# A fused attention and mixture-of-experts block: head squares computed by ScalarE, one pair of PSUM banks for the scores, gate and up for all tokens in two banks of their own

## The diff under test

The square of each q/k tile is now always an ACT instruction that reads the SBUF copy qk; it has two buffers, and POOL's square is gone. The scores have one pair of banks, S, so that each half of a head's scores waits for the tanh of the half before. The two banks set free, GA and GB, take gate and up of a feed-forward tile for all 512 tokens; M7 no longer holds them, and gate activation and products are one instruction each for 512 tokens, not two for 256. On PE gate and up come once a slot, after the q/k projection, and the second half of the scores comes after the v projection; on ACT the copy of the transposed attention output comes after the first exponential of the next head. The last feature stage, after all heads, alternates between S and GA/GB in place of S[0] and S[1].

```diff
-        sq = sb("sq", [P, 2 * GW])
+        sq = sb("sq", [P, 2, 2 * GW])
...
-        th = sqT[:, 0:SEQ // 2]
-        ga_ = sqT[:, SEQ // 2:SEQ]
+        th = sqT[:, :]
...
-        S = [ps(f"S{i}", [P, 2, SEQ]) for i in range(2)]
+        S = ps("S0", [P, 2, SEQ])
         O = ps("O", [P, SEQ])
         ACC = ps("ACC", [P, SEQ])
         M6 = ps("M6", [P, SEQ])
         M7 = ps("M7", [P, SEQ])
+        GA = ps("GA", [P, SEQ])
+        GB = ps("GB", [P, SEQ])
...
# POOL
-                        if act_squares(b):
-                            pool.wait_ge(sqa_d, a + 1)
-                        else:
-                            hold(pool, ss_rdy, a)
-                            nc.gpsimd.tensor_tensor(sq[:], qk[:, par, t].rearrange("p r n -> p (r n)"),
-                                                    qk[:, par, t].rearrange("p r n -> p (r n)"),
-                                                    ALU.mult).then_inc(sq_d, 1)
-                            pool.wait_ge(sq_d, a + 1 - SQUARES_ACT)
+                        pool.wait_ge(sqa_d, a + 1)
...
# ACT
-                        nc.scalar.activation(pr[:, k, 2 * u:2 * u + 2, :], S[u][:], ACT.Tanh,
+                        nc.scalar.activation(pr[:, k, 2 * u:2 * u + 2, :], S[:], ACT.Tanh,
...
-                    gate(b, tile, 0)
...
-                        if isinstance(b, int) and a < SQUARES_ACT:
-                            if a:
-                                act.wait_ge(ss_rdy, a)
-                            nc.scalar.activation(sq[:], proj_banks(b)[0][:], ACT.Square).then_inc(sqa_d, 1)
...
-                    if tile:
-                        gate(b, tile, 1)
                     tanh(b, h, 0)
+                    gate(b, tile)
                     if live(b, h, 8):
 
                         g, a = (h + 8) % HEADS // GH, s + 8
@@ -570,8 +552,14 @@
                         nc.scalar.activation(Vh[:, i, GH * g:GH * g + GH, 0:DH],
                                              proj_banks(b)[1][:, 0:GW].rearrange("p (h d) -> p h d", d=DH), ACT.Copy,
                                              scale=rV[:, i:i + 1]).then_inc(v_ev, 1)
-                    if tile == 0:
-                        gate(b, tile, 1)
+                    if live(b, h, 12):
+
+                        par, a = ((h + 12) // GH) % 2, s + 12
+                        act.wait_ge(qk_ev, a + 1)
+                        if a >= 2:
+                            act.wait_ge(ss_rdy, a - 1)
+                        nc.scalar.activation(sq[:, a % 2], qk[:, par, i].rearrange("p r n -> p (r n)"),
+                                             ACT.Square).then_inc(sqa_d, 1)
                     tanh(b, h, 1)
                     if h == 7 and batch(b + 1):
 
@@ -580,14 +568,6 @@
                         act.wait_ge(hQ_rdy, b + 2)
                         for part in range(2):
                             nc.scalar.activation(hV[part][:], hQ[part][:], ACT.Copy).then_inc(hV_rdy, 1)
-                    j = (h - 3) // 2
-                    if h % 2 and live(b, h, -3):
-
-                        n = PAIRS * b + j
-                        act.wait_ge(ot_ps, n + 1)
-                        if j == 0 and not first(b, 1):
-                            act.wait_ge(wo_ps, b)
-                        nc.scalar.activation(OT[:, j % PAIRS, :], M7[:], ACT.Copy).then_inc(ot_rdy, 1)
                     if batch(c) and h == 5:
                         act.wait_ge(lg_ps, b)
                         nc.scalar.activation(ACC[:, 0:NT * E], ACC[:, 0:NT * E], ACT.Exp,
@@ -596,15 +576,23 @@
                         exponential(b, h + 1, 0)
                     else:
                         exponential(b + 1, 0, 0)
-
-                def gate(b, tile, a):
+                    j = (h - 3) // 2
+                    if h % 2 and live(b, h, -3):
+
+                        n = PAIRS * b + j
+                        act.wait_ge(ot_ps, n + 1)
+                        if j == 0 and not first(b, 1):
+                            act.wait_ge(wo_ps, b)
+                        nc.scalar.activation(OT[:, j % PAIRS, :], M7[:], ACT.Copy).then_inc(ot_rdy, 1)
+
+                def gate(b, tile):
 
                     if batch(b - 1) and 0 <= tile < NJ:
-                        n = 2 * NJ * (b - 1) + 2 * tile + a
-                        act.wait_ge(gu_ps, n + 1)
-                        if not isinstance(b, int) or n:
+                        n = NJ * (b - 1) + tile
+                        act.wait_ge(g_ps, n + 1)
+                        if n:
                             act.wait_ge(gu_rd, n)
-                        nc.scalar.activation(th, M7[:, 0:SEQ // 2], ACT.Tanh, scale=0.5).then_inc(th_d, 1)
+                        nc.scalar.activation(th, GA[:], ACT.Tanh, scale=0.5).then_inc(th_d, 1)
...
# PE
-                    if not isinstance(b, int) or s >= 1:
-                        pe.wait_ge(tanh_d, 2 * (s - 1) + u + 1)
+                    if s + u:
+                        pe.wait_ge(tanh_d, 2 * s + u)
                     r = k % RING
                     for a in range(2):
                         ks = slice((2 * u + a) * P, (2 * u + a + 1) * P)
-                        mm(S[u][:, a, :], QK[:, 1, r, ks], QK[:, 0, r, :], start=True, stop=False)
-                        last = mm(S[u][:, a, :], KS[:, r, ks], QK[:, 0, r, :], start=False, stop=True)
+                        mm(S[:, a, :], QK[:, 1, r, ks], QK[:, 0, r, :], start=True, stop=False)
+                        last = mm(S[:, a, :], KS[:, r, ks], QK[:, 0, r, :], start=False, stop=True)
...
-                    if ffn and h % 2:
-                        gate_up(b, tile, 0)
...
-                    if ffn and tile:
-                        gate_up(b, tile, 1)
-                    if live(b, h, 1):
-                        scores(b, h, 1)
+                    if ffn:
+                        gate_up(b, tile)
                     if live(b, h, 8):
 
                         g = (h + 8) % HEADS // GH
@@ -745,12 +727,12 @@
                                 pe.wait_ge(v_evac, s + 8)
                         elif live(b, h, 12):
                             pe.wait_ge(qk_ev, s + 13)
-                            if isinstance(b, int) and s + 12 < SQUARES_ACT:
-                                pe.wait_ge(sqa_d, s + 13)
                         elif live(b, h, 5):
                             pe.wait_ge(t_ev, s + 6)
                         mm3(proj_banks(b)[1][:, 0:GW], part(hV, slice(i * P, (i + 1) * P)),
                             part(wqkv_sb, g, slice(2 * GW, 3 * GW))).then_inc(v_ps, 1)
+                    if live(b, h, 1):
+                        scores(b, h, 1)
...
-                    elif batch(c) and h == FFN0:
-                        pe.wait_ge(gu_rd, 2 * NJ * c + 2)
...
-                def gate_up(b, tile, a):
+                def gate_up(b, tile):
                     c = b - 1
                     w = NJ - 1 if tile == 0 else tile - 1
-                    h = FFN0 + tile
-                    n = 2 * NJ * c + 2 * tile + a
-                    if a == 1:
+                    n = NJ * c + tile
+                    if n:
                         pe.wait_ge(gu_rd, n)
-                    elif tile == 0:
+                    if tile == 0:
                         if first(c):
                             pe.wait_ge(w_rdy, GROUPS + 2)
                             pe.wait_ge(ld_wd, 16)
                         pe.wait_ge(h2_hi, b)
                         pe.wait_ge(h2_split, b)
-                        if live(b, h, -4):
-                            pe.wait_ge(ot_rdy, PAIRS * b + 2)
-                    else:
-
-                        if tile == 1:
-                            pe.wait_ge(gu_rd, n)
-                        else:
-                            pe.wait_ge(hj_rdy, (NJ - 1) * c + tile - 1)
-                        if h % 2 == 0 and live(b, h, -4):
-                            pe.wait_ge(ot_rdy, PAIRS * b + (h - 4) // 2 + 1)
-                    q = slice(a * SEQ // 2, (a + 1) * SEQ // 2)
-                    mm3(M7[:, 0:SEQ // 2], part(wg_sb, w), part(h2, q))
-                    mm3(M7[:, SEQ // 2:SEQ], part(wu_sb, w), part(h2, q)).then_inc(gu_ps, 1)
+                    mm3(GA[:], part(wg_sb, w), part(h2)).then_inc(g_ps, 1)
+                    mm3(GB[:], part(wu_sb, w), part(h2)).then_inc(u_ps, 1)
...
                 def spread(b, tile):
-                    c = b - 1
-                    pe.wait_ge(gu_rd, 2 * NJ * c + 2 * tile + 2)
+                    c, h = b - 1, FFN0 + tile
                     if tile == 1:
                         pe.wait_ge(cT_rdy, b)
+                    else:
+                        pe.wait_ge(hj_rdy, (NJ - 1) * c + tile - 1)
+                    if live(b, h, -4) and h % 2 == 0:
+                        pe.wait_ge(ot_rdy, PAIRS * b + (h - 4) // 2 + 1)
                     mm(M7[:], expand[:, tile - 1, :], cT_sb[:], start=True, stop=True).then_inc(cb_ps, 1)
...
# DVE
-                    if ffn:
-                        hidden(b, tile, 0)
```

(59 more changed lines are left out.)

## What the kernel has to compute

```python
def _L0_attn_ref(tokens, norm_w, Wq, Wkv, Wo, q_gamma, k_gamma):
    x = _rmsnorm(tokens, norm_w)
    q = x @ Wq
    k, v = jnp.split(x @ Wkv, 2, axis=-1)
    q, k, v = (split(q), split(k), split(v))          # 16 heads of 64
    q = _head_rmsnorm(q, q_gamma)                     # x / norm(x) * (gamma + 1) * 8
    k = _head_rmsnorm(k, k_gamma)
    sim = jnp.einsum('bhid,bhjd->bhij', q, k)
    sim = jnp.tanh(sim / SOFTCLAMP) * SOFTCLAMP * DIM_HEAD ** (-0.5)
    attn = jax.nn.softmax(sim, axis=-1)
    out = jnp.einsum('bhij,bhjd->bhid', attn, v)
    return out.transpose(0, 2, 1, 3).reshape(b, n, HEADS * DIM_HEAD) @ Wo
...
def _moe_forward(...):
    tidx, tw = _route(x, router_weight, e_bias)       # 4 of 16 experts per token
    g = jnp.einsum('th,eih->tei', x, gate_w)
    u = jnp.einsum('th,eih->tei', x, up_w)
    yo = jnp.einsum('tei,ehi->teh', jax.nn.silu(g) * u, down_w)
    combine = jnp.zeros((T, E)).at[jnp.arange(T)[:, None], tidx].add(tw)
    return jnp.einsum('te,teh->th', combine, yo) + _mlp(x, sh_gate_w, sh_up_w, sh_down_w)
...
h = _layernorm(x) * (1 + ca) + sa
x = x + ga * _L0_attn_ref(h, ...)
h = _layernorm(x) * (1 + cb) + sb
x = x + gb * _L0_ffn_ref(h, ...)
```

## Where the time went without the edit

| | |
|---|---|
| time, median of 3 runs (range) | 1272.75 us (1271.61 to 1275.71) |
| the profiled execution: its time, its span | 1273.69 us, 1271.9 us |
| PE busy | 1019.0 us (80%) |
| POOL busy | 1055.6 us (83%) |
| DVE busy | 923.0 us (73%) |
| ACT busy | 888.2 us (70%) |
| PE weight loads busy | 721.3 us (57%) |

### Profiler output for the unedited kernel

One profiled execution on the slowest core, in us unless ns is written; L12 is line 12 of the kernel. 1 busy time (PEld: TensorE's weight loads), 2 busy tenths in 40 slices (PEclk: granted clock), 3 DMA queues, 4 the chain that ended last, 5 costly groups with the idle time before them and its releaser, 6 DMA issues. The chain is left out here.

```text
span 1271.9 us, 27415 instructions
## 1 busy us (share of the span) xinstructions
PE 1019.0 (80%) x10662; PEld 721.3 (57%) x10662; DVE 923.0 (73%) x2029; ACT 888.2 (70%) x1268; POOL 1055.6 (83%) x774
## 2 busy tenths in 40 slices
PE   2467777878898798878898798978898798978767
PEld 2245555556665566556665566656665566655544
DVE  4755566677877878787877878787877877776646
ACT  1368787677778777777778777777778777776511
POOL 2578898899999999999999999999999999993200
PEclk9978898889999999989999999989999999989979
DMA  5001000100010000100010000100010000100000
GB/s 184 0 18 26 18 18 18 34 18 18 2 43 18 18 19 18 44 18 18 2 42 19 19 18 18 43 18 18 2 34 18 18 18 19 34 18 18 1 17 9
DMA packets 19649, 30.16 MB, mean 24 GB/s; under 512 B 2112, under 2 KB 14400, under 8 KB 19392
## 3 DMA queue, kind: packets, MB, share of 16 engines
q1 hardware_dynamic: 19520, 28.40, 8.2%
HBM read 9.52 MB, written 2.10 MB: 9 GB/s over the span
## 5 line engine op out<-in xcount | busy, mean ns | idle before, releaser
L1081 DVE TENSOR_TENSOR pl<-pr,ph 128x2048 f16<-128x2048 f32 x128 | 345.4, 2698 | 14.9 <-POOL ph L442 14.4
L442 POOL TENSOR_SCALAR ph<-pr 128x2048 f16<-128x2048 f32 x128 | 243.3, 1901 | 81.2 <-ACT pr L493 81.2
L493 ACT ACTIVATE pr<-pr 128x1024 f32<-128x1024 f32 x256 | 270.8, 1058 | 0.0
L484 ACT ACTIVATE pr<-S 128x1024 f32<-128x1024 f32 x256 | 261.4, 1024 | 0.4 <-PE S L649 0.4
L665 PE MATMUL O<-Vh,ph 128*128 128x65 f16 x2048 | 214.1, 199 | 4.3 <-DVE O_sb L1094 4.3
L466 POOL TENSOR_SCALAR qks<-qk 128x512 f16<-128x512 f32 x128 | 207.5, 1621 | 11.2
L666 PE MATMUL O<-Vl,ph 128*128 128x64 f16 x2048 | 213.4, 198 | 0.0
L667 PE MATMUL O<-Vh,pl 128*128 128x65 f16 x2048 | 213.2, 199 | 0.0
L648 PE MATMUL S<-QK 128*128 128x512 f16 x512 | 201.9, 394 | 3.5 <-DMA KS<-QK 3.5
L665 PEld LDWEIGHTS O<-Vh,ph 128*128 128x128 f16 x2048 | 195.3, 101 | 9.3 <-issue 4.3
L649 PE MATMUL S<-QK,KS 128*128 128x512 f16 x512 | 199.4, 389 | 0.0
(11 more groups left out here) (206 smaller groups left out, 2214.2 us busy)
## 6 DMA issues: line engine op xcount, KB each, us to landing
KS<-QK SPq DMA_DIRECT2D x64, 256.0 KB, 3.7
x_in<-in_x SPq DMA_DIRECT2D x8, 256.0 KB, 3.0
x<-in_x SPq DMA_DIRECT2D x8, 256.0 KB, 3.4
out<-hb SPq DMA_DIRECT2D x8, 256.0 KB, 2.8
pr<-in_wqkv SPq DMA_DIRECT2D x1, 1536.0 KB, 9.1
OT<-in_wg SPq DMA_DIRECT2D x1, 576.0 KB, 11.2
OT<-in_wu SPq DMA_DIRECT2D x1, 576.0 KB, 12.1
wd_sb<-in_wd SPq DMA_DIRECT2D x1, 576.0 KB, 13.0
```

Source lines behind the costliest of these rows:

```text
L442: nc.gpsimd.tensor_scalar(ph[:, h % 2].rearrange("p a q -> p (a q)"), pr[:, h % 2].rearrange("p a q -> p (a q)"), 1.0, 0.0, ALU.mult, ALU. ...
L484: nc.scalar.activation(pr[:, k, 2 * u:2 * u + 2, :], S[u][:], ACT.Tanh, scale=QSCALE * QSCALE / SOFTCLAMP).then_inc(tanh_d, 1)
L493: nc.scalar.activation(half, half, ACT.Exp, scale=SOFTCLAMP * DH ** -0.5).then_inc(exp_d, 1)
L1081: V.tensor_tensor(pl[:, h % 2], pr[:, h % 2], ph[:, h % 2], ALU.subtract).then_inc(plo_rdy, 1)
```

## Measured

The kernel now needs 3.3% less time.

| | before | after |
|---|---|---|
| time, median (range) | 1272.26 us (1271.61 to 1275.71) | 1231.13 us (1230.35 to 1231.39) |
| ratio after to before, 95% interval | | 0.967 (0.9652 to 0.9689) |
| span of the profiled execution | 1271.9 us | 1229.7 us |
| PE, DVE, ACT, POOL busy | 1019.0, 923.0, 888.2, 1055.6 us | 999.8, 888.8, 927.7, 857.8 us |

What follows compares the result with a forecast made beforehand. POOL, 95% busy, was taken to bound some 107 heads, and PE after the change: 107 x (8.93 - 8.3) = 67 us, plus a few us in the first batch, gives 1203 us, 1170 to 1245 in 8 of 10.

Steps and rivals of the forecast that it cites:

- The square leaves POOL: POOL, each head: the change takes off 1.57 us of POOL's 8.48 us, leaving about 6.9 us.
- The first batch gains a few us: First batch, where PE waited for ACT's squares: a gain of a few us.
- The main term: 107 heads, from about 190 to 1145 us: each goes from 8.93 to 8.3 us, a gain of 67 us.
- the small term: The few us to be gained in the first batch, where PE waited for ACT's squares.
- The square costs ACT about 0.60 us a head: ACT, each head: 6.9 us of work plus about 0.60 us of square, less 0.1 us for gates: about 7.4 us.
- POOL bounds all heads from 190 to 1145 us: Kernel before, some 107 of 128 heads: POOL, busy 121.5 us of 128 (95%), bounds these stretches.
- One pair of score banks fits easily: Scores and tanh: each half waits for the tanh before; 4 to 4.5 us in all, well inside a head.
- The new order: PE's order: no cost given; the V projection's 25.6 us wait over 57 heads mostly vanishes in nine heads of sixteen.
- PE becomes the bound: After the change PE, in order, bounds each head: 7.8 us of work and 0.5 us of waits, about 8.3 us.
- Gate and up in banks of their own remove ACT's wait for M7: ACT's gate: its first half no longer waits for M7, 44.1 us over 57 heads, 0.8 us a head.

## Afterwards

### Why the prediction was right in its direction and too high in its gain

The forecast was 1203 us, in 1170 to 1245; the time is 1231.1 us. The gain comes from what was done to the squares: from the 28th tile on they left POOL, and those before it no longer hold up PE. The other three parts nearly cancel. Point by point:

- **The square leaves POOL, and that makes the kernel faster: right, and it is the main cause.** With the squares changed as here and nothing else, the kernel before took 1230.2 us, all of the gain. With the squares put back on POOL from the 28th tile on, the changed kernel took 1267.5 us, 36 us more, and POOL was busy for 120.6 us of 128 again. Together with the next point this bounds what POOL's relief is worth: some 26 to 36 us.
- **The first batch gains a few us, as PE no longer waits for ACT's squares: right, and sized far too small.** Up to the end of the first batch the changed kernel gained 15.7 us. POOL made no square in that time before; ACT made them out of bank M6, PE waited 42.6 us for them, and this wait is gone. The main term had been put at 67 us for 107 heads, and from the second batch on the change gained only some 26 us. So the total owes part of its nearness to the small term having been so much larger.
- **The square costs ACT about 0.60 us a head, which it can bear: right.** It took 0.644 us, of which part overlaps the instructions beside it: without any square ACT was busy for 0.46 us a head less. That kernel, which leaves the head norms out, took 1232.0 us, no less than with them.
- **POOL bounds all heads from 190 to 1145 us, since it is 95% busy: wrong for half of them.** In heads 8 to 15 of a batch POOL was busy for 66.3 us of 69.9 before. With the squares alone taken off it was busy for 53.8 us of 71.0, and the half took 70.7 us on average in place of 69.9. In the changed kernel with the squares back on POOL the half took 66.3 us, so POOL could do this work faster than it did. The likely limit of those heads is the feed-forward chain through bank M7, where PE waited for DVE's product (15.7 us in 509 us) and ACT for PE's gate and up (44.1 us); no run frees M7 and changes nothing else. In the middle batches only heads 0 to 7 gained by the squares alone, 4.9 us a batch.
- **One pair of score banks fits easily, two times (1.0 us of scores and 1.02 us of tanh) in a head of over 8 us: this step failed.** The sum left out the queues. PE and ACT each work in a fixed order, and the tanh that frees the pair stands behind ACT's exponential and its copy of qk, while the V projection and the values stand behind PE's wait. Added to the squares with PE's order unchanged, the single pair made the kernel 238 us slower (1468.0 us); with the V projection moved ahead of the second half of the scores it was still 1372.2 us, 112 us above the same kernel with two pairs. About half of these 112 us is PE idle for longer. The other half, 55 us, is PE busy for longer with the same matmuls at a lower granted clock (0.919 against 0.956), for which the forecast had no term.
- **The new order was priced at nothing: the second term that failed.** With squares by ACT and two pairs, the V projection moved ahead of the second half of the scores alone cost 30 us (1259.8 us). Standing ahead of the V projection, the scores fill the time in which ACT copies the q/k projection out of M6, the bank that V needs too; with the scores behind it, PE's wait for that copy doubled, from 12.8 to 26.2 us in 509 us. PE was also busy for 21 us more in all, with a clock of 0.956 against 0.967, so how the 30 us divide between wait and clock stays open.
- **PE becomes the bound with 7.8 us of work and 0.5 us of waits, 8.3 us a head: half right.** No engine is full now; PE is nearest. A head takes 139.8/16 = 8.74 us. From 445 to 954 us PE was busy for 436.4 us of 509, which is 7.5 us of a head, and idle for 1.25 us in place of 0.5. Three of its waits, for the copy of qk, for DVE's product in M7 and for the tanh, make up 25.9 + 18.8 + 10.9 = 55.6 us of the 72.6 us idle.
- **Gate and up in banks of their own remove ACT's wait for M7: right, and worth far more than was said, but spent at once.** That wait was 44.1 us in 509 us and is gone. From the kernel with squares by ACT, the new order and one pair (1372.2 us) to the changed kernel (1231.1 us) it is 141 us. This step also brings gate and up to one place a slot, where 1.4 us of matmuls stand between the q/k and the V projection, gathers ACT's gate and DVE's products, and moves ACT's copy of the attention output. How the 141 us divide among these was not tried, and neither was the changed kernel with the second half of the scores left ahead of the V projection.

The account from before to after, each step with the ones before it in place: squares to ACT -43 us, PE's order +30 us, one pair of score banks +112 us, GA and GB with whole-row gate and up -141 us, together -42 us. Both the 142 us of cost and nearly all of the 141 us of return were missing from the forecast, and that they cancel is luck: either one alone, added to the forecast, lies far outside 1170 to 1245 us. The change pays 142 us for one pair and the new order, and gets 141 us back from the two banks set free. The parts interact, and another order of the steps would divide them otherwise: with the squares left on POOL from the 28th tile on, the three other parts and the new squares of the first 27 tiles together gain 6 us: 14 us up to the end of the first batch, less a net loss of 8 us after it.

One of PE's new waits, in the timeline of the changed kernel in a slot of heads 8 to 15:

```profile
710.66 0.38 PE L819 MATMUL M<-cT_sb,expand 128*128 128x512 f16 x1
...
711.29 0.47 DVE L1025 SCALAR_TENSOR_TENSOR Vl<-M,rV,Vh 128x256 f16<-128x256 f32 x1
...
711.68 0.68 DVE L1069 SCALAR_TENSOR_TENSOR xh<-xh,GA 128x512 f32<-128x512 f32 x1
...
712.49 0.69 DVE L1076 SCALAR_TENSOR_TENSOR hb<-xh,GB 128x512 f32<-128x512 f32 x1
...
713.26 0.69 DVE L1040 TENSOR_TENSOR hj<-hb,M 128x512 f32<-128x512 f32 x1
...
714.10 0.63 PE L622 MATMUL M<-ident,O_sb 128*128 128x128 f32 x4 [1.57 <-DVE hj L1040]
```

M7 holds the spread routing weights from 710.7 us on, but DVE reads them only after the V remainder and two whole-row products, so the transposes of the attention output wait 1.57 us for the bank. Before, the products of the first half had been made earlier in the slot. That the whole-row products are late on DVE is what the trace shows; moving them was not tried.

The kernel uses 8 banks: S, O, ACC, M6, M7, GA and GB are 2 + 6, and the kernel before had 4 + 4. The Trainium skill, page "PSUM — Partial Sum Buffer", section "Specifications (TRN2)", gives 8 banks of 512 f32 values a partition, which is why the feed-forward layer can get two only if the scores give up two. The allocations in both kernels agree with it; no run here tried a ninth.

### What to carry to other kernels

Change one part at a time when a change bundles several: here the squares were the whole gain, and three other parts, from +112 to -141 us each, cancelled. Look also where in the run a gain falls: 16 of 41 us came from the start, where the engine thought to be the bound had done none of the work that was taken off it. Busy for 95% of a stretch does not mean that the engine sets its time; that shows only when the stretch gets shorter with the engine relieved. Measure it stretch by stretch, not over the kernel. When a buffer goes from two to one between engines that each work in a fixed order, add up what stands in both queues between its release and its next use, and see what the waiting engine could do meanwhile; the durations of the two instructions alone had made it look free here.

### What the hardware showed that was not expected

POOL's busy time contained waits for DVE. One POOL instruction (the f16 rounding of a q/k tile, f32 in, 128x512) takes either 0.62 or 2.54 us. The timeline of the kernel before has a slow one beside DVE's remainder, and then a fast one:

```profile
701.00 3.12 DVE L1081 TENSOR_TENSOR pl<-pr,ph 128x2048 f16<-128x2048 f32 x1 [0.94 <-POOL ph L442]
...
702.07 2.54 POOL L466 TENSOR_SCALAR qks<-qk 128x512 f16<-128x512 f32 x1
...
714.07 0.62 POOL L466 TENSOR_SCALAR qks<-qk 128x512 f16<-128x512 f32 x1
```

The slow one starts inside the remainder, a DVE instruction with two SBUF inputs, and ends 0.5 us after it. Of the 128 roundings 66 are slow before and 46 after, and every one of them overlaps a remainder by 2.05 us or more; no fast one (0.62 us) overlaps one by more than 0.6 us. The remainder itself takes 2.28 us at best and 3.12 us here. All 128 roundings took 207.5 us before and 168.9 us after, 38.6 us less. POOL's busy time fell by 197.8 us in all, 43.6 us more than the 154.2 us of its squares. The square's own price shows the same: 77 of the 101 took 1.04 us and none of these overlaps a remainder, 24 took 3.1 us and each overlaps one by 2.2 us. So the mean of 1.5 to 1.6 us was one third waiting. By the Trainium skill, page "GPSIMD Engine Reference", section "1. Specifications", POOL shares its SBUF interfaces with DVE and contends with DVE instructions that have two SBUF inputs; the trace agrees.
